# Causal attention inside the block of the routed experts of the layer before it

### Which function is being tuned?

```python
def _moe_core(x, gate_w, w13, w2):          # 32 experts, 4 for each token
    ...
    buf = jnp.zeros((E, C, x.shape[1]), x.dtype).at[sorted_eid, pos].set(x[tok], mode='drop')
    gu = jnp.einsum('ech,ehf->ecf', buf, w13)
    g, u = jnp.split(gu, 2, axis=-1)
    act = jax.nn.silu(g) * u
    eo = jnp.einsum('eci,eih->ech', act, w2)
    out_slots = eo[sorted_eid, pos]
    routed = jnp.zeros_like(x).at[tok].add(out_slots * flat_w[order][:, None])
    return routed
...
x = x + _L0_ffn_ref(_layernorm(x, axis=-1), ...)    # ends with: residual + routed + shared
x = x + _L1_attn_ref(_layernorm(x, axis=-1), L1_attn_w_qkv, L1_attn_w_o)   # causal, 16 heads of 16
```

### Which lines change?

`moe_slots` now calls `attention16`, which goes on in the same block, takes its large tiles from buffers of the experts and its six PSUM operands from their banks. The experts' store is closed behind the attention. Each gather of a tile has a semaphore of its own, and the adds wait for one gather each. On GpSimd the first root comes after three of tile 1's four gathers. The two fills of V2 come ahead of VectorE's loop. The body of the experts is indented one step less and otherwise unchanged.

```diff
-def attention16(nc, C, tag, segments, ahead=None, slots=None, route=None, room=None):
+def attention16(nc, C, tag, segments, ahead=None, slots=None, route=None, room=None, behind=None):
...
-    m = Store(nc)
-    with m.stack:
+    m = behind.store if behind else Store(nc)
+    with ExitStack() if behind else m.stack:
...
+        if behind:
+            p_q, p_k, p_s, p_t, p_v, p_o = behind.banks
+        else:
...
-        block = m.stack.enter_context(nc.Block())
+        block = behind.block if behind else m.stack.enter_context(nc.Block())
...
             if slots:
-                slots.fetch(pool, 1, 0)
-                for n in range(NT):
+                for k in range(3):
+                    slots.fetch(pool, 1, k)
+                root(0)
+                slots.fetch(pool, 1, 3)
+                slots.fetch(pool, 2, 0, 1)
+                slots.rope.product(pool, 2)
+                for n in range(1, NT):
                     if n + 1 < NT:
-                        slots.fetch(pool, n + 1, 1)
+                        slots.fetch(pool, n + 1, 2, 3)
                     root(n)
                     if n + 2 < NT:
-                        slots.fetch(pool, n + 2, 0)
+                        slots.fetch(pool, n + 2, 0, 1)
                     slots.rope.product(pool, (2, 3, 6, 7, 0, 1, 4, 5)[n])
...
             if causal:
+                dve.memset(V2[:, :, :, :, :], 0.0).then_inc(zeroed, 1)
+                dve.wait_ge(zeroed, 1)
+                for par in range(2):
+                    col = par * (HD + 1) + HD
+                    dve.memset(V2[64 * par:64 * par + 64, :, :, :, col:col + 1], 1.0).then_inc(zeroed, 1)
                 for n in range(-2, TILES + 2):
...
                     at(n + 2, norm_a)
-                    if n == -2:
-                        dve.memset(V2[:, :, :, :, :], 0.0).then_inc(zeroed, 1)
...
-        self.fetched = [g.sem(f"fetched{u}") for u in range(NROWS)]
+        self.fetched = [[g.sem(f"fetched{u}_{k}") for k in range(K0)] for u in range(NROWS)]
...
-    def fetch(self, pool, n, *halves):
+    def fetch(self, pool, n, *ks):
...
-        for k in [2 * half + i for half in halves or (0, 1) for i in range(2)]:
+        for k in ks:
...
-        dve.wait_ge(self.fetched[n % NROWS], 16 * K0 * (n // NROWS + 1))
         for k in range(K0):
+            dve.wait_ge(self.fetched[n % NROWS][k], 16 * (n // NROWS + 1))
             dve.scalar_tensor_tensor(xt, self.rows[:, n % NROWS, k, :], self.w4[:, n, k:k + 1], xt, ALU.mult, ALU.add).then_inc(self.summed, 1)
...
+class Behind:
+    def __init__(self, store, block, banks):
+        self.store, self.block, self.banks = store, block, banks
...
-        p_x = [e.ps(f"m0px{i}", [P, DC, CAP]) for i in range(2)]
-        p_h = [e.ps(f"m0ph{i}", [P, 2, CAP]) for i in range(2)]
-        p_y = [e.ps(f"m0py{i}", [P, ST, D]) for i in range(2)]
+        b_x, b_h, b_y = (e.ps(f"m0p{k}", [P, 2, 512]) for k in "xhy")
...
-        with nc.Block() as block:
+        block = e.stack.enter_context(nc.Block())
...
-                rows.fetch(pool, 0)
+            rows.fetch(pool, 0, 0, 1, 2, 3)
...
+        attention16(nc, C, "a1", (("causal", w_a1),), slots=rows,
+                    room=Room(bufs.h2.rearrange("p n d -> p (n d)"), floats[0], ssg.rearrange("p q t -> p (q t)"), floats[1],
+                              xg.rearrange("p n s d -> p (n s d)"), rg.rearrange("p n e w -> p (n e w)")),
+                    behind=Behind(e, block, (p_s[0], p_s[1], b_x, b_h, b_y[:, 0, :], b_y[:, 1, :])))
...
-            moe_slots(nc, C, a, rows, bufs, split, w_x["wo"])
-        attention16(nc, C, "a1", (("causal", w_a1),), slots=rows)
+            moe_slots(nc, C, a, rows, bufs, split, w_x["wo"], w_a1)
```

More of the change, by code:

```diff
@@ L160, in attention16 @@
         nb = sb(f"{tag}nb", [P, H])
[L161 to L166, removed]
+        if behind:
+            p_q, p_k, p_s, p_t, p_v, p_o = behind.banks
+        else:
+            p_q = ps(f"{tag}pq", [P, 512])
+            p_k = ps(f"{tag}pk", [P, 512])
+            p_s = ps(f"{tag}ps", [P, 2, 512])
+            p_t = ps(f"{tag}pt", [P, 2, 512])
+            p_v = ps(f"{tag}pv", [P, 512])
+            p_o = ps(f"{tag}po", [P, 512])
         p_qg = p_q[:, 0:D].rearrange("p (g t) -> p g t", g=DC)
@@ L1953, in __init__ @@
         self.rows = g.sb("rows", [P, NROWS, K0, D])
-        self.fetched = [g.sem(f"fetched{u}") for u in range(NROWS)]
+        self.fetched = [[g.sem(f"fetched{u}_{k}") for k in range(K0)] for u in range(NROWS)]
         self.summed = g.sem("summed")
-    def fetch(self, pool, n, *halves):
+    def fetch(self, pool, n, *ks):
         if n >= NROWS:
             pool.wait_ge(self.summed, K0 * (n - NROWS + 1))
-        for k in [2 * half + i for half in halves or (0, 1) for i in range(2)]:
+        for k in ks:
             pool.indirect_dma_start(self.rows[:, n % NROWS, k, :], None, self.C["slots_out"],
                                     bass.IndirectOffsetOnAxis(ap=self.slot[:, 0, n, k:k + 1], axis=0),
-                                    bounds_check=SLOTS - 1, oob_is_err=False).then_inc(self.fetched[n % NROWS], 16)
+                                    bounds_check=SLOTS - 1, oob_is_err=False).then_inc(self.fetched[n % NROWS][k], 16)
     def add(self, dve, n):
         xt = self.C["x"][:, n, :]
-        dve.wait_ge(self.fetched[n % NROWS], 16 * K0 * (n // NROWS + 1))
         for k in range(K0):
+            dve.wait_ge(self.fetched[n % NROWS][k], 16 * (n // NROWS + 1))
             dve.scalar_tensor_tensor(xt, self.rows[:, n % NROWS, k, :], self.w4[:, n, k:k + 1], xt, ALU.mult, ALU.add).then_inc(self.summed, 1)
             dve.wait_ge(self.summed, K0 * n + k + 1)
+class Behind:
+    def __init__(self, store, block, banks):
+        self.store, self.block, self.banks = store, block, banks
 class SlotBuffers:
@@ L2200, in places, with moe_slots @@
         ins.then_inc(self.pos_ok, 1)
-def moe_slots(nc, C, a, rows, bufs, split, wo):
+def moe_slots(nc, C, a, rows, bufs, split, wo, w_a1):
     x, ident = C["x"], C["ident"]
@@ L2221, in moe_slots @@
         sap = e.sb("m0sap", [P, 2, 2, CH], F16)
-        p_x = [e.ps(f"m0px{i}", [P, DC, CAP]) for i in range(2)]
-        p_h = [e.ps(f"m0ph{i}", [P, 2, CAP]) for i in range(2)]
-        p_y = [e.ps(f"m0py{i}", [P, ST, D]) for i in range(2)]
+        b_x, b_h, b_y = (e.ps(f"m0p{k}", [P, 2, 512]) for k in "xhy")
+        p_x = [b_x[:, i, :].rearrange("p (c t) -> p c t", c=DC) for i in range(2)]
+        p_h = [b_h[:, i, :].rearrange("p (w t) -> p w t", w=2) for i in range(2)]
+        p_y = [b_y[:, i, :].rearrange("p (s d) -> p s d", s=ST) for i in range(2)]
         p_s = [e.ps(f"m0ps{i}", [P, CH]) for i in range(2)]
@@ L2235, in slots_of @@
             return dram[k * CAP:k * CAP + CAP, :].rearrange("(p s) d -> p s d", s=ST)
-        with nc.Block() as block:
[L2238 to L2273, removed]
-                rows.fetch(pool, 0)
[L2276 to L2339, removed]
-                        ins = pe.matmul(p_y[n % 2][:, 0, :], sap[:, q, sa, o:o + P], ws[:, sw, GU:GU + D],
-                                        start=(k == 0), stop=(k == 2))
-                    ins.then_inc(sy_ok, 1)
-                def turn(k):
-                    pe.wait_ge(xin[k % NX], 16 * (k // NX) + 16)
-                    if k >= 2:
-                        pe.wait_ge(xl_ok, k - 1)
-                    for c in range(DC):
-                        for s in range(ST):
-                            ins = pe.transpose(p_x[k % 2][:, c, P * s:P * s + P], xg[:, k % NX, s, P * c:P * c + P], ident[:, :])
-                    ins.then_inc(xt_ok, 1)
-                def hidden(k):
-                    u = k % 2
-                    pe.wait_ge(xl_ok, k + 1)
-                    pe.wait_ge(gl_ok, k + 1)
-                    if k >= 2:
-                        pe.wait_ge(act_ok, k - 1)
-                    for which in range(2):
-                        i = 0
-                        for c in range(DC):
-                            for sw, sx in PASSES:
-                                ins = pe.matmul(p_h[u][:, which, :], wg[:, u, sw, P * (2 * c + which):P * (2 * c + which) + P],
-                                                xs[:, u, sx, c, :], start=(i == 0), stop=(i == 5))
-                                i += 1
-                    ins.then_inc(gu_ok, 1)
-                def down(k):
-                    u = k % 2
-                    pe.wait_ge(act_ok, k + 1)
-                    pe.wait_ge(din[k // 4 % ND], 16 * (k // 4 // ND) + 16)
-                    if k >= 2:
-                        pe.wait_ge(yo_ok, k - 1)
-                    else:
-                        pe.wait_ge(sx_ok, NT)
-                    for s in range(ST):
-                        ins = pe.matmul(p_y[u][:, s, :], ac[:, u, P * s:P * s + P], rd[:, k // 4 % ND, k % 4, :], start=True, stop=True)
-                    ins.then_inc(y_ok, 1)
-                turn(0)
-                turn(1)
-                for k in range(E0):
```

(243 more changed lines are left out.)

### What does the profiler show before the change?

One profiled execution on the slowest core, in us unless ns is written; L12 is line 12 of the kernel. 1 busy time (PEld: TensorE's weight loads), 2 busy tenths in 40 slices (PEclk: granted clock), 3 DMA queues, 4 the chain that ended last, 5 costly groups with the idle time before them and its releaser, 6 DMA issues.

```text
span 931.2 us, 16611 instructions
## 1 busy us (share of the span) xinstructions
PE 800.3 (86%) x5619; PEld 531.3 (57%) x5626; DVE 656.9 (71%) x1388; ACT 552.3 (59%) x1735; POOL 304.3 (33%) x266
## 2 busy tenths in 40 slices
PE   3898887549999178957999999999779999999997
PEld 2677665417877147724677777778434444444443
DVE  2775587848985389639999999896535555566664
ACT  1778766236776157736878777776334444444442
POOL 1111245740000577117545555541012222222220
PEclk9999999569999589989999999999989999999999
DMA  9970001126995221010000000002234444444421
GB/s 299 401 301 2 2 13 47 69 89 233 321 337 207 76 71 56 1 54 1 1 2 1 1 2 1 1 2 75 78 83 121 119 117 118 117 117 116 121 84 46
DMA packets 35888, 90.82 MB, mean 98 GB/s; under 512 B 6502, under 2 KB 9065, under 8 KB 35306
## 3 DMA queue, kind: packets, MB, share of 16 engines
q1 hardware_dynamic: 32746, 81.63, 26.8%
q0 software_dynamic: 3072, 8.30, 2.8%
HBM read 67.71 MB, written 22.29 MB: 97 GB/s over the span
## 4 chain that ended last, share of the span: by engine, by line
PE 46%; DVE 6%; ACT 2%; issue 1%; POOL 1%; DMA 1%; DVEq 0%; SPq 0%; ACTq 0%
PE xpr L1532 9%; PE xps L1532 9%; PE xpr L1430 7%; PE xpt L1547 5%; PE xpo L1547 4%; PE xpo L1477 4%; PE xps L1445 2%; PE xpo L1467 2%; PE xpt L1487 1%; PE xpt L1453 1%; DVE xqr L1737 1%; POOL xsr L1109 1%; DVE xt L1723 1%; DVE xqr L1720 1%; DVE xmx L1742 0%
## 5 line engine op out<-in xcount | busy, mean ns | idle before, releaser
L1124 POOL TENSOR_TENSOR m1ws<-rows,m1ws 128x768 f16<-128x768 f32 x33 | 54.1, 1641 | 202.9 <-ACT rows L1386 171.9
L1264 ACT ACTIVATE xsq<-xt 128x512 f16<-128x512 f32 x66 | 41.5, 629 | 111.3 <-DVE xt L1823 111.3
L1532 PE MATMUL xps<-red,m1ws 128*128 128x512 f16 x396 | 92.4, 384 | 2.6 <-DVE xt L1823 2.6
L1532 PE MATMUL xpr<-red,m1ws 128*128 128x512 f16 x396 | 91.9, 382 | 1.4 <-DVE xt L1823 1.4
L1104 POOL TENSOR_TENSOR xqr<-xqr,xt 128x512 f32<-128x512 f32 x48 | 66.2, 1380 | 53.1 <-DVE xt L1723 52.7
L1827 DVE TENSOR_TENSOR xsq<-xt,xsq 128x512 f16<-128x512 f32 x66 | 45.6, 691 | 41.9 <-ACT xsq L1264 41.7
L1962 POOL DMA_INDIRECT rows<-slots_out,slot x32 | 33.5, 1047 | 113.2 <-DMA slots_out<-m0yo 101.4
L1532 PEld LDWEIGHTS xps<-red,m1ws 128*128 128x128 f16 x396 | 39.1, 99 | 50.4 <-issue 5.1
L1532 PEld LDWEIGHTS xpr<-red,m1ws 128*128 128x128 f16 x396 | 39.0, 99 | 48.7 <-issue 3.5
L1201 ACT ACTIVATE xsq<-xpr 128x128 f32<-128x128 f32 x192 | 50.6, 284 | 15.8 <-PE xpr L1430 15.6
L1547 PE MATMUL xpt<-xsq,m1ws 128*128 128x512 f16 x198 | 49.4, 387 | 6.3 <-DVE xsq L1827 6.3
(11 more groups left out here) (301 smaller groups left out, 2034.4 us busy)
## 6 DMA issues: line engine op xcount, KB each, us to landing
rows<-in_m_w SPq DMA_DIRECT2D x33, 384.0 KB, 4.0
slots_in<-m0h SPq DMA_DIRECT2D x1, 8192.0 KB, 26.5
m0rg<-in_m_wgu SPq DMA_DIRECT2D x16, 512.0 KB, 5.4
m0xg<-slots_in SPq DMA_DIRECT2D x32, 256.0 KB, 3.8
slots_out<-m0yo SPq DMA_DIRECT2D x32, 256.0 KB, 3.1
ang<-wt_dram SPq DMA_DIRECT2D x20, 256.0 KB, 3.8
turns<-wt_dram SPq DMA_DIRECT2D x20, 256.0 KB, 3.9
red<-wt_dram SPq DMA_DIRECT2D x20, 256.0 KB, 3.8
```

The lines of the kernel that those rows point to most:

```text
L1124: pool.tensor_tensor(ws[:, u, 1, :], raw[:, u, :], ws[:, u, 0, :], ALU.subtract).then_inc(prep_ok, 1)
L1532: ins = pe.matmul(bank, part(u, sw, c, which), hx[:, sh, c, CH * q:CH * q + CH], start=(i == 0), stop=(i == 5))
```

### What were the times without the change?

| what | us |
|---|---|
| median of 3 runs (lowest to highest) | 937.77 (936.4 to 938.04) |
| the profiled execution's own time | 932.93 |
| its span | 931.2 |
| TensorE busy | 800.3 (86%) |
| VectorE busy | 656.9 (71%) |
| ScalarE busy | 552.3 (59%) |
| GpSimd busy | 304.3 (33%) |

### Faster or slower?

The kernel needs nearly the same time, 0.35% less.

The kernel after takes 934.41 us, the median of 20 runs (931.28 to 938.68), against 937.93 us for the kernel before in 20 runs beside it (932.77 to 940.65). The ratio is 0.9965, with a 95% interval of 0.9952 to 0.9978: faster by about 3.3 us, between 2 and 4.5.

The account below looks back on a forecast made before the run. The prediction saw no engine full around the change, but a serial chain on GpSimd opening the attention. 3.9 us less 1.3 and some dispersion gave about 2.9 off 937.8: 934.9 us, between 931.8 and 938.2.

Parts of the forecast that it names:

- the gap on GpSimd: Start of attention: GpSimd idle 4.22 us between tile 0's last gather and the new block; the change removes this boundary.
- the second root: GpSimd's inverse root for tile 1, begun at 326.78 before; predicted to move earlier by about 3.9 us.
- TensorE's start: TensorE's first transpose of the attention, at 321.04 before; predicted near 316.3, 4.7 us earlier.
- the lost gap: GpSimd's removed idle time before tile 1's gathers; claimed to bring 3.9 us that lasts through the stage.
- a backlog: Between 340 and 360 us, VectorE busy 9.04 and 9.41 of 10 us, GpSimd 7.27 and 7.16; their queued work simply starts earlier.
- the store's exit behind the attention: Closing the experts' buffers, with semaphore clear and barrier, now follows the attention; one more clear there, costing about 1.3 us.
- The rival that did not come: Attention start: VectorE's adds overlap GpSimd's gathers and lose the gain, leaving the later clear, 939 us; slower by over 0.2%: 0.09.

### Why the prediction came out as it did

**The main cause.** The boundary between the experts' block and the attention kept GpSimd idle for 4.22 us between the gathers of tile 0 and those of tile 1. GpSimd's gathers and its first root (the inverse root that a tile's norm needs) start the attention's pipeline, and it had no slack there. Without the boundary tile 1's gathers start 3.9 us earlier, counted from the first gather of tile 0, and the stage behind the attention begins 3.9 us earlier in the profile; the time falls by 3.3 us (ratio 0.9965, 0.9952 to 0.9978). With the common block alone, without the new order, semaphores and fills, the kernel took 934.90 us, 0.9972 of before (0.9948 to 0.9996). With about 3.7 us of small operations put on GpSimd alone between those gathers, all else as in the kernel after, it took 1.0006 of before (0.9980 to 1.0033), and with twice as many 1.0027 (1.0000 to 1.0054). In these two, tile 1's first gather was 3.64 and 7.29 us later than in the kernel after, and the next stage began 4.33 and 8.61 us later.

**Where the prediction was right.** It said 934.9 us; measured were 934.4. It took the gap on GpSimd as what the change removes. It placed tile 1's first gather 5.3 us behind tile 0's first (5.28 measured) and moved the second root by 3.9 us (3.94). TensorE's start was to move by 4.7 us and moved by 5.28.

**Which terms were mis-sized.** It took 3.9 us, the lost gap, as what lasts through the stage, since VectorE and GpSimd carry a backlog. In the one profile of the kernel after, every root from tile 4 on came 5.3 us earlier, 1.3 more than that. It took 1.3 us as the price of the store's exit behind the attention. VectorE's wait there grew from 0.95 to 1.55 us, 0.6; the five profiled kernels with the common block show 1.55, the two without it 0.95. Another 0.7 us, which the prediction did not have, went in after's profile to a last projection of 1.80 us instead of 1.13, at TensorE's lower clock; the profiles of the other six kernels, the one before and the five of the experiments, do not show that loss (there the last two residuals lie 4.6 us apart, after 5.3). So 5.3 less 0.7 and 0.6 is 3.9 in the profile, where the prediction's terms, 3.9 less 1.3, make 2.6 and it settled on 2.9. That the total was near comes in part from terms that erred in opposite directions.

**Why the extra 1.3 us is not settled.** Between the second root and that of tile 5 the kernel before takes 34.3 us, after 32.9, and the other five profiled kernels between 31.9 and 35.2. Kernels with the same start on GpSimd differ there: the common block alone needs 35.2, although its second root is as early as after's. Part of this goes with TensorE's clock, as the last section shows: in the profile of the kernel after it does not fall again until 88 us behind the first gather; in the other six it rises earlier and falls a second time within 40 us of it. With the first root put behind all four gathers of tile 1 the clock fell a second time, as in the kernel before; there the root of tile 5 came 4.0 us earlier than before, the last residual 3.9 and the next stage 3.3. That is the prediction's 3.9, less 0.6 for the exit.

**What the order is worth.** Everything but the common block gave a median of 934.74 us and a ratio of 0.9993 (0.9963 to 1.0023). That median is as low as with the common block alone, so these two times do not tell which part made the gain; what speaks for the block is the start of GpSimd's chain in the traces and the kernels with GpSimd late. Putting the first root behind four gathers in the kernel after gave 0.9947 (0.9926 to 0.9968): the new order and the semaphores of single gathers bring the first root forward by 1.1 to 1.3 us, but no gain in time from them was shown, and one of up to 0.37%, 3.5 us, was not excluded.

**The rival that did not come.** VectorE's adds were to suffer beside GpSimd's gathers. In the kernel after each add of tile 0 ran beside a gather and took 0.48 to 0.49 us; the median of all 32 adds is 0.485. What does lengthen an add is GpSimd's product of a rope table: the add that started 0.1 us after the start of a product of 1.28 us took 1.46 us and ended 0.29 us after it. In three other profiled kernels such an add took 1.19 to 1.54 us, and each ended 0.29 us after the product. The Trainium skill, "SBUF — State Buffer", section "Who interferes with whom", says that a VectorE instruction with two SBUF inputs contends with a GpSimd instruction that reads SBUF; this case's add and product agree with it, 1.46 against 0.48 us. That cost is in the kernel before too: four adds took 3.47 us there in tiles 2 and 3, against 2.07 in tile 0.

### What carries over to other kernels?

A boundary between two stages is priced by the engine that opens the next one: ask what that engine could already do, and what it waits for. A busy share (GpSimd's here was 33% of the span) says nothing of slack at that place; a few harmless operations put on one engine alone do, and doubling them shows whether the answer is in proportion. When a difference is a third of a per cent, lay the traces over each other at an event ahead of the change, since the spans of two single executions can hide it.

### What did the runs show of the hardware that was not expected?

TensorE's clock can fall a second time within the start of the pipeline. In these rows, busy time in stretches of 2 us, the kernel after works at the lower of the two levels (0.50, 1.2 GHz) 24 us behind its first gather and then reaches the full one (2.4 GHz), where it stays until close to the end of the stage. (After the stretch and its length come the busy us and the number of instructions of TensorE's matmuls, its weight loads, VectorE, ScalarE and GpSimd, then the granted clock, the DMA share and GB/s.)

```profile
334.24:336.24 2.00, 2.00 (x8) 1.82 (x8) 1.98 (x5) 2.00 (x11) 1.71 (x3) 0.50 0.30 82
336.24:338.24 2.00, 1.57 (x12) 0.37 (x15) 1.89 (x4) 1.97 (x10) 1.68 (x3) 0.84 0.24 70
338.24:340.24 2.00, 2.00 (x28) 1.55 (x21) 1.97 (x2) 0.43 (x2) 1.83 (x2) 1.00 0.21 66
```

In the kernel with GpSimd 3.7 us late the clock has risen earlier, TensorE then finds nothing to do, and it falls again:

```profile
334.38:336.38 2.00, 0.36 (x2) 0.00 (x0) 1.86 (x6) 0.93 (x5) 1.61 (x3) 1.00 0.23 66
336.38:338.38 2.00, 0.00 (x0) 0.00 (x0) 1.96 (x5) 2.00 (x12) 1.51 (x2) 0.80 0.26 70
338.38:340.38 2.00, 1.21 (x6) 0.38 (x10) 1.93 (x3) 1.63 (x8) 1.97 (x2) 0.50 0.31 88
340.38:342.38 2.00, 2.00 (x18) 0.88 (x15) 0.75 (x2) 0.00 (x0) 1.53 (x3) 0.50 0.12 43
```

In the last of these rows TensorE is busy throughout at 0.50 and VectorE, for which the later roots wait, only 0.75 of 2 us. It does not take a late start. With the first root behind all four gathers, where tile 1's gathers start as early as in the kernel after, it falls again too:

```profile
336.34:338.34 2.00, 0.00 (x0) 0.00 (x0) 1.98 (x5) 2.00 (x11) 1.71 (x3) 1.00 0.27 84
338.34:340.34 2.00, 0.84 (x2) 0.13 (x2) 1.89 (x4) 1.97 (x10) 1.67 (x3) 0.65 0.23 70
340.34:342.34 2.00, 2.00 (x17) 0.80 (x16) 1.08 (x1) 0.05 (x1) 1.83 (x2) 0.50 0.21 66
```

Of the seven profiled kernels only the kernel after shows no second fall there. From the third root to the fifth it takes 16.7 us; the kernel before takes 17.5 and four others, two with an early start and the two late ones, 18.0 to 18.7. In the kernel with everything but the common block the second fall lies ahead of the third root, and that stretch takes 15.3. So the slope of more than one for one under lateness comes in part from what it is measured against: compared with the kernel that has the root behind four gathers, the first lateness, 3.63 us at tile 1's first gather, moved the next stage by 3.70 us, and the second, 7.28 us, by 7.98. No run held the clock still, so it is a coincidence seen in profiles and not a cause shown. The Trainium skill, "TensorE: Matmul & The Clock Gate", section "HAM oscillation — how this bites in real kernels", describes TensorE throttled anew after waits in a loop; here the rows agree in that the fall follows a stretch of 0.00 us busy.
